# Each transfer of 125 rows issued as one of 112 and one of 13 partitions, in a graph layer on one core

**Profile.** The page is one execution under the profiler, slowest core; times in us unless marked ns, Lnnn a source line. Parts: engine busy times, 40 slices in busy tenths (PEclk is TensorE's granted clock), DMA queues, the critical chain, the costliest instruction groups (busy, mean ns, idle before and its releaser), DMA issues.

```text
span 3384.5 us, 71235 instructions
## 1 busy us (share of the span) xinstructions
PE 2864.5 (85%) x20469; PEld 2342.3 (69%) x20470; DVE 2228.6 (66%) x5634; ACT 1388.4 (41%) x3848; POOL 2299.4 (68%) x2230
## 2 busy tenths in 40 slices
PE   4467777877888988988889888888875999999999
PEld 2345555555767776767667766667663899999998
DVE  4256666666666666666666666666655677777776
ACT  2121211112333333333333333333332777777776
POOL 1047777777777777777777777777775665555662
PEclk8678999998999999999999999999997999999999
DMA  4444444443343333333333333333332101111010
GB/s 142 130 132 138 124 111 131 127 111 103 106 109 107 108 107 109 106 108 106 108 108 107 108 107 108 107 108 106 106 102 72 33 27 35 36 36 36 28 33 21
DMA packets 177163, 317.14 MB, mean 94 GB/s; under 512 B 37592, under 2 KB 121624, under 8 KB 177113
## 3 DMA queue, kind: packets, MB, share of 16 engines
q0 software_dynamic: 82848, 229.85, 25.1%
q1 hardware_dynamic: 81405, 73.75, 7.4%
q10 hardware_dynamic: 12860, 12.90, 1.3%
HBM read 284.27 MB, written 32.10 MB: 93 GB/s over the span
## 4 chain that ended last, share of the span: by engine, by line
PE 26%; POOL 24%; issue 19%; DMA 17%; DVE 8%; ACT 3%; SPq 1%; DVEq 1%; POOLq 0%; ACTq 0%
POOL G L562 23%; DMA G<-feat_d,idx 13%; PE bank L1582 8%; PE bank L1768 7%; PE bank L1790 4%; DMA xn_d<-xn 2%; PE bank L1676 2%; DVE hs L1395 2%; DVE acc L1079 2%; ACT hs L865 1%; ACT hid L865 1%; PE bank L1541 1%; SPq L395 1%; DMA blk_d<-tpi 1%; PE bank L1759 1%
## 5 line engine op out<-in xcount | busy, mean ns | idle before, releaser
L562 POOL DMA_INDIRECT G<-feat_d,idx x1712 | 1851.3, 1081 | 530.5 <-issue 469.6
L1582 PE MATMUL bank<-G,S 128*125 128x260 f32 x3424 | 967.4, 415 | 239.1 <-DVE acc L1079 233.3
L1582 PEld LDWEIGHTS bank<-G,S 128*125 128x125 f32 x3424 | 617.0, 196 | 510.9 <-DVE acc L1079 374.4
L1106 DVE TENSOR_TENSOR G<-G 128x1024 f32<-128x1024 f32 x428 | 522.1, 1220 | 31.3 <-ACT G L694 22.6
L694 ACT ACTIVATE G<-arg 128x16 f32<-128x16 f32 x428 | 92.4, 216 | 1014.0 <-DVE arg L1099 1013.1
L1093 DVE TENSOR_TENSOR arg<-G,bank 128x16 f32<-128x16 f32 x428 | 73.1, 171 | 630.0 <-DMA G<-feat_d,idx 627.9
L686 ACT ACTIVATE ST<-bank 125x512 bf16<-125x512 f32 x428 | 253.8, 593 | 488.0 <-PE bank L1541 488.0
L1079 DVE TENSOR_TENSOR acc<-bank,acc 125x260 f32 x858 | 365.3, 426 | 62.7 <-issue 21.5
L1395 DVE TENSOR_TENSOR hs<-hid,hs 128x500 fp32r<-128x500 f32 x300 | 246.7, 828 | 186.9 <-ACT hs L865 183.9
L1541 PE MATMUL bank<-ident,S 128*125 128x128 f32 x1712 | 310.3, 306 | 6.2 <-DVE S L1065 6.2
L1554 PEld LDWEIGHTS bank<-nodep,ST 125*128 125x128 bf16 x5136 | 219.1, 97 | 128.2 <-issue 62.6
(11 more groups left out here) (218 smaller groups left out, 4596.2 us busy)
## 6 DMA issues: line engine op xcount, KB each, us to landing
G<-feat_d,idx POOLq DMA_INDIRECT x1712
xm<-xT_d SPq DMA_DIRECT2D x100, 125.0 KB
feat_d<-fe ACTq DMA_DIRECT2D x10, 634.8 KB
xin<-in_x SPq DMA_DIRECT2D x10, 625.0 KB
xn_d<-xn SPq DMA_DIRECT2D x10, 625.0 KB
xT_d<-xT ACTq DMA_DIRECT2D x10, 625.0 KB, 8.7
xr<-xn_d SPq DMA_DIRECT2D x50, 125.0 KB
base_d<-ob SPq DMA_DIRECT2D x50, 125.0 KB
```

The costliest lines, as they stand in the source:

```text
L562: pool.indirect_dma_start(G[:, j, :], None, feat_d, bass.IndirectOffsetOnAxis(ap=idx[:, j:j + 1], axis=0)).then_inc(s_g[bt], 16)
L1106: dve.tensor_tensor(features, features, slots[:, :, D:ROW].unsqueeze(3).to_broadcast([128, BATCH, H, HD]), ALU.mult).then_inc(s_msg, 1)
L1582: done = pe.matmul(bank[2 + q][0:P, 0:ROW], S[:, bt, j, :], G[:, bt * BATCH + j, :], start=(u == 0), stop=(u == PAIR - 1))
```

**Starting point.**

- median time: 3379.98 us
- span of the profiled execution: 3384.5 us
- busy: TensorE / VectorE / ScalarE / GpSimd: 85% / 66% / 41% / 68%
- DMA moved: 317.14 MB, mean 94 GB/s
- opening stage, 0 to 210 us: DMA 130 to 142 GB/s in the first two slices
- gather stage, 210 to about 2590 us: GpSimd 0.7 busy, DMA 102 to 138 GB/s
- expert stage, from about 2590 us: TensorE 0.9 or more busy, DMA 21 to 39 GB/s

**Reference program.**

```python
xn = _layernorm(x, axis=-1)
x = x + _L0_gnn_ref(xn, W, attn_l, attn_r, bias, src, dst) + _L0_mix_ref(xn[None], ...)[0]
x = x + _L0_ffn_ref(_layernorm(x, axis=-1)[None], ...)[0]
...
# _L0_gnn_ref
feat = (h @ W).reshape(N, H, D)
e = leaky_relu(el[src] + er[dst])
alpha = softmax of e over the edges of one dst
rst = segment_sum(feat[src] * alpha[..., None], dst)
```

**Change tried.** Every transfer with 125 rows on its outer dimension is issued as two on the same queue and the same semaphore: partitions 0 to 111 and partitions 112 to 124. The waits on these semaphores count 32 for a block and no longer 16. Transfers of 128 rows, the gathers and all computation stay.

```diff
@@ new helper
+WIDE = 112
...
+def rows_dma(engine, to, of, semaphore):
+
+    engine.dma_start(to[0:WIDE], of[0:WIDE]).then_inc(semaphore, 16)
+    engine.dma_start(to[WIDE:P], of[WIDE:P]).then_inc(semaphore, 16)
...
@@ opening stage, SyncE
-                sp.dma_start(xin[:, v, :, :], blocks_of(x, i * 2 + v, P)).then_inc(s_xin[v], 16)
+                rows_dma(sp, xin[:, v, :, :], blocks_of(x, i * 2 + v, P), s_xin[v])
...
-                sp.dma_start(blocks_of(xn_d, r, P), xn[:, v, :, :]).then_inc(s_xns[v], 16)
+                rows_dma(sp, blocks_of(xn_d, r, P), xn[:, v, :, :], s_xns[v])
...
@@ gather stage, SyncE
-                sp.dma_start(xr[:, :], xn_d[ds(m * P, P), :]).then_inc(s_xr, 16)
+                rows_dma(sp, xr[:, :], xn_d[ds(m * P, P), :], s_xr)
...
-                sp.dma_start(base_d[ds(m * P, P), :], ob[:, :]).then_inc(s_os, 16)
+                rows_dma(sp, base_d[ds(m * P, P), :], ob[:, :], s_os)
...
@@ expert stage, SyncE
-                    sp.dma_start(to[:, :, :], of[ds(j * MT * P, MT * P), :].rearrange("(s p) n -> p s n", p=P)
-                                 ).then_inc(m_b, 16)
+                    rows_dma(sp, to[:, :, :], of[ds(j * MT * P, MT * P), :].rearrange("(s p) n -> p s n", p=P), m_b)
...
-                sp.dma_start(out[ds(j * MT * P, MT * P), :].rearrange("(s p) n -> p s n", p=P),
-                             rows_of_tile[:, :, 0:D]).then_inc(m_st, 16)
+                rows_dma(sp, out[ds(j * MT * P, MT * P), :].rearrange("(s p) n -> p s n", p=P),
+                         rows_of_tile[:, :, 0:D], m_st)
...
@@ opening stage, ScalarE
-                act.dma_start(feat_d[ds(r * (AU * P), AU * P), :].rearrange("(u p) n -> p u n", p=P),
-                              fe[:, v, :, :]).then_inc(s_fes[v], 16)
+                rows_dma(act, feat_d[ds(r * (AU * P), AU * P), :].rearrange("(u p) n -> p u n", p=P),
+                         fe[:, v, :, :], s_fes[v])
...
@@ one of the waits (all those on these semaphores are doubled alike)
-                dve.wait_ge(s_xns[v], i * 16)
+                dve.wait_ge(s_xns[v], i * 32)
```

More of the change, by code:

```diff
@@ L450, in _ @@
                 sp.wait_ge(s_xts[v], 16 * (AR // 2))
-                sp.wait_ge(s_xns[v], 16 * (AR // 2))
+                sp.wait_ge(s_xns[v], 32 * (AR // 2))
             sp.wait_ge(s_nt, 1)
@@ L495, in _ @@
                 store_base(m)
-            sp.wait_ge(s_os, 16 * NT)
+            sp.wait_ge(s_os, 32 * NT)
             def load_base(j):
@@ L518, in _ @@
             store_out(NJ - 1)
-            sp.wait_ge(m_st, 16 * NJ)
+            sp.wait_ge(m_st, 32 * NJ)
         @block.gpsimd
@@ L555, in _ @@
             for v in range(2):
-                pool.wait_ge(s_fes[v], 16 * (AR // 2))
+                pool.wait_ge(s_fes[v], 32 * (AR // 2))
             def gather(bt, k):
@@ L578, in base_rows @@
                 pc.start(j * 8 * MT - 4 * MT)
-                pool.wait_ge(m_b, (j + 1) * 48)
+                pool.wait_ge(m_b, (j + 1) * 96)
                 settle(pool)
@@ L648, in features @@
                 if u == 0:
-                    past(act, s_fes[v], i * 16)
+                    past(act, s_fes[v], i * 32)
                 act.activation(nodes[:, ds(t, 1), :].rearrange("p t h -> p (t h)"),
@@ L702, in _ @@
             for v in range(2):
-                act.wait_ge(s_fes[v], 16 * (AR // 2))
+                act.wait_ge(s_fes[v], 32 * (AR // 2))
             zero_sums(fe_part)
@@ L971, in first_round @@
                 ch.start(r * (AU + 1))
-                dve.wait_ge(s_xin[v], (i + 1) * 16)
+                dve.wait_ge(s_xin[v], (i + 1) * 32)
                 for u in range(AU):
@@ L1137, in _ @@
             for v in range(2):
-                dve.wait_ge(s_xns[v], 16 * (AR // 2))
+                dve.wait_ge(s_xns[v], 32 * (AR // 2))
             dve.memset(vb[:, :, :, 128:129], 1.0)
@@ L1226, in first_residual @@
                 dve.wait_ge(s_po, m + 1)
-                dve.wait_ge(s_xr, (m + 1) * 16)
+                dve.wait_ge(s_xr, (m + 1) * 32)
                 dve.tensor_tensor(res[:, 0, :], bank[5][0:P, 0:D], xr[:, :], ALU.add).then_inc(s_res, 1)
@@ L1240, in result @@
             def result(m):
-                past(dve, s_os, m * 16)
+                past(dve, s_os, m * 32)
                 dve.tensor_scalar(ob[:, :], res[:, 1, :], zs[:, 18:19], zs[:, 23:24],
@@ L1438, in _ @@
             weights_low(0)
-            dve.wait_ge(m_b, 48)
+            dve.wait_ge(m_b, 96)
             for s in range(MT):
@@ L1817, in tile_of_experts @@
                             router_2(j + 1)
-            pe.wait_ge(s_os, 16 * NT)
+            pe.wait_ge(s_os, 32 * NT)
             rows_T(0)
```

**Estimate beforehand.** It took only the opening to be bound by transfers, on few DMA engines: start 17, rounds 90, blk_d wait 15 and tail 12 us, saving 65 to 75 us, plus perhaps 3 us twice in the experts. Forecast 3308 us, range 3285 to 3342.

**Effect.** Change in run time: -3.0%.

The kernel takes 3280.2 us (median of 4 runs, 3275.91 to 3283.23) against 3380.18 us before (4 runs): 100.0 us less. The ratio is 0.9701, with a 95% interval of 0.9689 to 0.9713.

What follows compares the result with a forecast made beforehand.

Steps and rivals of the forecast that it cites:

- The mechanism named for the opening: Opening: 125-row transfers fill few of the 16 DMA engines while the others idle; 112 rows split evenly.
- the gain of the opening: Opening, first 210 us: gathers would start at about 135 to 145 us, 65 to 75 us gained.
- that of the expert stage: Expert stage: starting loads shorten by perhaps 3 us, twice; later TensorE is full and hides the loads.
- The terms for start and rounds: Opening: 17 us of start, then ten rounds at 9 us with the hand-over, 90 us.
- The wait for blk_d: Opening: of the 27.32 us wait for the small blk_d transfer, 15 us would be left.
- The tail: End of the opening, before the gathers start: 12 us.
- The allowance for the added issues: Added issues, under 0.5 us each, fit SyncE's idle time except in the opening, some 10 us at most.
- That the gather stage keeps its time: Gather stage: as long as before, GpSimd issuing a gather every 1.4 us and no 125-row transfer holding it.
- The strongest way to the other side: Opening and experts: transfers already spread, second ones only add fixed cost; about 3390 us; slower was given 0.04.

**Why the prediction was right in its direction and outside its range.**

The time fell from 3380.2 to 3280.2 us; 3308 was forecast, between 3285 and 3342. The mechanism named for the opening was right. Two sizes failed: the gain of the opening, put at 65 to 75 us, was 90.4 in the profile, and that of the expert stage, put at some 6 us, was 17.5.

**That the 125-row transfers keep most DMA engines idle: right, and the main cause of the measured gain.** The prediction read a store of 24 us beside a 128-row block of the same size in 8.7 us, and a mean share of 0.42, as few engines full and the rest idle. With the split in the opening alone the kernel took 3288.5 us against 3375.4, 86.9 of the 100.0 us, and the gathers started at 122.6 us and not at 210.7. With the same number of transfers but cut at 115 and 10 rows, it took 3373.8 us: no gain. Cut at 100 and 25, 3299.9 us. Before, a slice of the opening stands at 0.3 busy and 119 to 121 GB/s again and again, which is 5 of 16 engines; after, the share is 0.96 and the rate 272 GB/s. Five or six DMA packets are under way at once for 71% of the time from 20 to 190 us before, and fifteen or more for 84% of that from 20 to 113 us after. The Trainium skill, "DMA: Bandwidth & Descriptors", section "Why a DMA increments its semaphore by 16 and not by 1", says that a transfer runs on the largest number of engines up to 16 that divides the slowest dimension of both its sides: by that rule 125 rows run on 5, 115 on 5, 100 on 10, 112 on 16 and 13 on 13. The order of the four times and the counts of packets in flight agree (five or six, five or six, nine to eleven, fifteen or more).

**That the gain of the opening would be 65 to 75 us: too small, 90.4 in the profile.** The sum had 17 us of start, ten rounds of 9 us, 15 us left of the wait for blk_d, a tail of 12 us, 134 us in all, and up to 11 more as an allowance for added issues. The terms for start and rounds were nearly right: 107 us by the sum, and the last feature store was issued at 112.7. Three terms failed.
- The wait for blk_d was counted in full on top of the rounds. It is 14.3 us long in the chain, as forecast, but loads and rounds already under way went on beside it: from one feature store to the next the rounds there took 10.4 and 12.5 us, where the nine intervals average 9.5. The prediction counted 15 us; the whole stretch to the last feature store came out 9.3 us under the 122 us that start, rounds and wait add to.
- The tail, from the last feature store to the first gather, was 7.6 us and not 12; before it was 18.1.
- The allowance for the added issues, up to 11 us on top of the rounds, was too large. SyncE, which before was held for 10 us and more at a time in the issue of one load or store, is now held for 3.1 us at most. The second issues of ScalarE's feature stores do stand in the chain, with 0.7 to 1.6 us each and 5.8 us in all, but inside the 9.5 us of a round.

That 9.5 us a round came near the 9 forecast is in part luck. The prediction priced a round by TensorE's 8 us at a clock of 0.67; after the change the granted clock is 0.91 over the rounds, and the DMA engines are 0.96 busy, near a limit of their own. The last four rounds take 8.1 us each at a clock of 1.00, with TensorE 0.76 busy and the DMA engines full; the chain there holds no landing of a transfer, but 20.2 of its 39 us are TensorE's multiplications by W and 5.6 are ScalarE in the issue of its stores. Which of the two limits would give first isn't shown.

**That the gather stage keeps its time: right.** From the first gather to the last it is 2371.4 us in both profiles, and the two parts alone gave 86.9 and 15.3 us, together about what the whole gave. That the two agree to 0.1 us is chance: in the six other profiles, with the transfers of that stage split or not, it is between 2358.7 and 2369.5 us.

**That the experts gain 3 us twice and then hide their loads: half right, and the other step that failed.** The start gained nearly what was forecast: from the last gather to the copy of the first pair's transposes 35.7 us became 33.1, and from there to the second pair's 28.9 became 26.5, together 5.0. But "later TensorE is full and hides them" was wrong. A pair of blocks took 30.08 us before and 29.58 after, and 0.50 us on 23 pairs is 11.5 us. With the expert stage alone split the kernel gained 15.3 us. TensorE is 0.97 busy there, which looked like a floor, but it is fed by VectorE's subtractions hs (the exact hidden layer less the rounded one), and these shrank from 843 to 796 ns each; twelve for a pair are 0.56 us. In two neighbouring stretches they take 665 ns while GpSimd waits and transfers run, and 917 while it works and none does; over 570 us of the stage before, none of the 96 with GpSimd idle beside it is over 680 ns, and the 91 with GpSimd at work take 970 on average. This fits the Trainium skill, "SBUF — State Buffer", section "Who interferes with whom", which says that an instruction of VectorE with two inputs in SBUF contends with one of GpSimd that reads SBUF. The transfers thus seem to act on the stage by moving GpSimd's work against VectorE's.

What was not settled by a run is what places GpSimd's work well. It isn't the number of engines: with one unsplit load in place of three the pair took 29.17 us, and with the cut at 100 rows, on fewer engines, 29.33. Nor is a sooner landing always better: with the loads issued one after another GpSimd began 9.0 us after the issue, and at once 5.5, with 29.76 and 29.74 us a pair. Over eight kernels the pair is shortest where it begins 7.2 or 7.3 us after the issue (29.33 and 29.17 us) and longest at 10.0 to 10.6 (30.05 to 30.38), which fits a best moment between the two, and the change lies on its early side. Over the same kernels the time of a pair followed the mean of hs, but for two pairs of neighbours 0.03 us apart or less, from 852 ns and 30.38 us down to 760 ns and 29.17 us. That hs is the cause and not only its companion is argued from the 0.56 against 0.50 us and wasn't isolated by a run. The chain doesn't settle it: hs are 8.3% of it before and 3.3% after, but 3.9% with the cut at 115 rows, where a pair took longest. The split of the stage's store, too, was never run without that of its loads.

**The strongest way to the other side**, that the transfers are already spread and a second one only adds its cost, is excluded: before, most of the opening has five or six packets in flight and not sixteen. The cost of a second transfer is small: cut at 115 and 10 rows it was there with almost nothing won by it, and the time, 3373.8 us against 3375.4, stayed within 0.2% of before.

**What to carry to other kernels.**

Look at the outermost dimension of every transfer that something waits for: 125 rows cost this kernel 87 us in an opening of 211, and a second transfer for 13 rows gave them back, while the same second transfer cut at the wrong row gave nothing. A mean DMA share is no measure of room: look at it in fine slices, and where it stands at one fraction and one rate again and again, as here at 0.3 and 120 GB/s, it may be that a few engines are full, as five of sixteen were here. And an engine at 0.97 may still have some tenths of a microsecond a round to give: here they went with when a third engine, GpSimd, worked beside VectorE, though that this is the cause was argued and not isolated.

**What the runs showed that was not expected.**

- The issuing engine itself was held. Before, with earlier 125-row transfers still under way, SyncE stood for 10.94 and 10.90 us in the issue of a load and a store of 625 KB, where other loads of this size were issued in 0.70 and 0.30 us; the chain had 12.36 us of it in one load:

```profile
59.75 12.36 SPq L395
72.16 9.84 SPq L403
82.04 27.32 DMA blk_d<-tpi
```

- The blk_d transfer of 3.5 KB shared this fate: 27.32 us in the chain before, 14.26 after, though it wasn't changed.
- The clock followed. From 60 to 120 us TensorE was granted 0.67 before and 0.93 after, with 23.4 and 41.5 us busy in those 60 us; of its two levels, 1.2 and 2.4 GHz, it was at the upper one most of the time once the transfers no longer kept it waiting.
